# Expert weights turned by DMA transposes, and unread matmuls in TensorE's waits

## The edit

The weights are loaded in 32 units of 128 rows (768 columns: 512 of w1 and 256 of w2), split unturned into high and low float16 by ScalarE and VectorE in SBUF, and turned into W by one DMA transpose a unit (128 x 1536 float16). Two buffers hold raw, two hold the split units. The factor norm_w moves from the weights to the centring of the tokens. TensorE gets matmuls that nothing reads (`keep_warm`), and five gram tiles of the next batch go ahead of the turning of the tokens. One pad, whose place is fixed, goes ahead of the weights. The diff, cut:

```diff
-U_SCALE = 64.0
+U_SCALE = 16.0
...
-    FILLS = ((0, 2, 4), (5, 2, 5), (5, 2, 5), (5, 2, 11))
+    UNIT = O + D
+    UNITS = C * E
+    FILLS = ((0, 0, 1, 5), (2, 2, 1, 6), (2, 2, 1, 6), (2, 2, 0, 0))
...
+        weights_in = sb("weights_in", [P, 4 * UNIT])
+        raw = weights_in[:, 0:2 * UNIT].rearrange("p (r n) -> p r n", r=2)
+        natural = weights_in[:, 2 * UNIT:4 * UNIT].bitcast(F16).rearrange("p (r n) -> p r n", r=2)
...
# SyncE
-            with sp.Fori(1, E // 2) as k:
-                for r in range(2):
-                    load_expert(k * 2 + r, r)
+            def load_unit(n):
+                e, q = divmod(n, C)
+                w1_e = w1.rearrange("e (r c) h -> (e r) (c h)", c=2)
+                sp.dma_start(raw[:, n % 2, 0:O], w1_e[e * D + q * P:e * D + (q + 1) * P, :]).then_inc(
+                    raw_loaded[n % 2], 16)
+                w2_e = w2.rearrange("e d i -> (e d) i")
+                sp.dma_start(raw[:, n % 2, O:UNIT], w2_e[e * D + q * P:e * D + (q + 1) * P, :]).then_inc(
+                    raw_loaded[n % 2], 16)
+            def turn_unit(n):
+                e, q = divmod(n, C)
+                own = W[:, e * WE:(e + 1) * WE].rearrange("p (m q n) -> p m q n", q=C, n=P)
+                sp.wait_ge(w_low, n + 1)
+                sp.dma_start_transpose(own[:, :, q, :], natural[:, n % 2, :]).then_inc(w_turned[n % 2], 16)
...
+            pad(E * REGION)
+            for n in range(UNITS):
+                turn_unit(n)
+                if n + 2 < UNITS:
+                    load_unit(n + 2)
...
# ScalarE
             def high_weights(n):
-                act.wait_ge(w_turned, n + 1)
...
-                act.activation(to, bank[6 + n % 2][:, :], ACT.Copy, scale=scale).then_inc(w_high, 1)
+                act.wait_ge(raw_loaded[n % 2], 32 * (n // 2 + 1))
+                wait(act, w_turned[n % 2], 16 * (n // 2))
+                act.activation(natural[:, n % 2, 0:UNIT], raw[:, n % 2, :], ACT.Copy, scale=W_SCALE).then_inc(w_high, 1)
# squares_of, behind t_out and the variances of the first half:
+                for n in fills(i, 1):
+                    high_weights(n)
# front: the former slots 1 and 2 are now 2 and 3, in their old places
...
# TensorE
+            def keep_warm(n):
+                for _ in range(n):
+                    pe.matmul(bank[5][:, :], ones[:, :], ones[:, :].unsqueeze(1).to_broadcast([P, 4, P]),
+                              start=True, stop=True)
...
             def front(i):
                 next_batch = i + 1 < B
+                early = 5 if i else 0
                 attend(i)
-                for n in fills(i, 0):
-                    turn_weights(n)
+                if next_batch:
+                    gram_of(i + 1, range(early))
...
                 if next_batch:
-                    gram_of(i + 1, range(2))
+                    gram_of(i + 1, range(early, early + 2))
+                keep_warm(6)
                 ranks_of(2 * i)
                 if next_batch:
-                    gram_of(i + 1, range(2, TB))
+                    gram_of(i + 1, range(early + 2, TB))
...
-                if next_batch:
-                    pe.wait_ge(xnT_copied, TB // 2 * (i + 2))
-                for n in fills(i, 1):
-                    turn_weights(n)
                 for p in range(2):
                     route(2 * i + 1, p)
+                keep_warm(6)
                 if next_batch:
                     mixer_of(i + 1)
                 ranks_of(2 * i + 1)
...
-                for n in fills(i, 2):
-                    turn_weights(n)
+            keep_warm(14)
             gram_of(0, range(TB))
...
+            keep_warm(10)
             mixer_of(0)
...
# VectorE
-                dve.tensor_scalar(t_of(j), tile_x(i, j), x_mv[:, at, 0:1], None, ALU.subtract).then_inc(t_ready, 1)
+                dve.scalar_tensor_tensor(out=t_of(j), in0=tile_x(i, j), scalar=x_mv[:, at, 0:1], in1=norm_all[:, :],
+                                         op0=ALU.subtract, op1=ALU.mult).then_inc(t_ready, 1)
...
             def low_weights(n):
...
-                dve.scalar_tensor_tensor(out=low, in0=bank[6 + n % 2][:, :], scalar=scale, in1=high,
-                                         op0=ALU.mult, op1=ALU.subtract).then_inc(w_low, 1)
+                dve.scalar_tensor_tensor(out=natural[:, n % 2, UNIT:2 * UNIT], in0=raw[:, n % 2, :], scalar=W_SCALE,
+                                         in1=natural[:, n % 2, 0:UNIT], op0=ALU.mult,
+                                         op1=ALU.subtract).then_inc(w_low, 1)
# front: slot 1 between tokens_of(i, 0) and choose(2 * i), slots 2 and 3 in the places of the former 1 and 2;
# no weights are left behind the last batch
```

More of the change, by code:

```diff
@@ L96, in moe_block @@
     CHUNKS = 2 * B
-    W1PART = C * O
-    W2PART = C * D
-    WE = 2 * (W1PART + W2PART)
+    UNIT = O + D
+    UNITS = C * E
+    WPART = C * UNIT
+    WE = 2 * WPART
     SCORE_SCALE = float(D // HEADS) ** -0.5
@@ L103, in moe_block @@
     HALF = [range(TB // 2), range(TB // 2, TB)]
-    FILLS = ((0, 2, 4), (5, 2, 5), (5, 2, 5), (5, 2, 11))
-    assert sum(sum(of) for of in FILLS) == 3 * E and TB == 8 and B == 4
+    FILLS = ((0, 0, 1, 5), (2, 2, 1, 6), (2, 2, 1, 6), (2, 2, 0, 0))
+    assert sum(sum(of) for of in FILLS) == UNITS and TB == 8 and B == 4
     def fills(i, slot):
@@ L148, in moe_block @@
         gate_b_all = sb("gate_b_all", [P, E])
-        norm = sb("norm", [P, C])
-        norm_scaled = sb("norm_scaled", [P, C])
+        norm_all = sb("norm_all", [P, D])
         pow_half = sb("pow_half", [P, B * TB])
@@ L191, in moe_block @@
         stage = sb("stage", [P, TB, ROW])
-        raw1 = sb("raw1", [P, 2, C, O])
-        raw2 = sb("raw2", [P, 2, C, D])
+        weights_in = sb("weights_in", [P, 4 * UNIT])
+        raw = weights_in[:, 0:2 * UNIT].rearrange("p (r n) -> p r n", r=2)
+        natural = weights_in[:, 2 * UNIT:4 * UNIT].bitcast(F16).rearrange("p (r n) -> p r n", r=2)
         cum = sb("cum", [P, 2, E])
@@ L240, in moe_block @@
         gate_rows = gate_rows.bitcast(BF16)
-        gate_parts = raw1[:].rearrange("p r c n -> p (r c n)").bitcast(BF16)
+        gate_parts = weights_in[:, 0:N // 2].bitcast(BF16)
         assert 2 * E == P // 4 and gate_parts.shape[1] == N
         gate_quarters = gate_parts.rearrange("p (t q i e) -> p t q i e", q=4, i=2, e=E)
[L244 to L249, removed]
+        b2_f = weights_in[:, N // 2:N // 2 + D]
+        b2_parts = weights_in[:, N // 2 + D:N // 2 + D + D // 2].bitcast(BF16)
+        wv_raw = weights_in[:, 0:C * D].rearrange("p (c d) -> p c d", c=C)
+        wo_raw = weights_in[:, C * D:2 * C * D].rearrange("p (c d) -> p c d", c=C)
+        gate_raw = weights_in[0:E, 2 * C * D:2 * C * D + D]
+        bias_f = weights_in[0:E, 2 * C * D + D:2 * C * D + D + O]
         bank = [ctx.enter_context(nc.psum_tensor(f"bank{i}", [P, 512], F32)) for i in range(8)]
@@ L311, in moe_block @@
         staged = sem("staged")
-        w_turned = sem("w_turned")
+        w_turned = [sem(f"w_turned{i}") for i in range(2)]
         w_high = sem("w_high")
@@ L386, in _ @@
             sp.dma_start(gate_raw, gate_w).then_inc(setup_loaded, 16)
-            sp.dma_start(norm[:], norm_w.rearrange("(c p) -> p c", p=P),
-                         allow_slow_non_contiguous=True).then_inc(setup_loaded, 16)
+            sp.dma_start(norm_all[:], norm_w.partition_broadcast(P)).then_inc(setup_loaded, 16)
             sp.dma_start(gate_b_all[:], gate_b.partition_broadcast(P)).then_inc(setup_loaded, 16)
@@ L396, in _, with pad @@
             sp.wait_ge(bias_ready, 1)
[L398 to L404, removed]
-            for r in range(2):
-                load_expert(r, r)
+            def load_unit(n):
[11 more added lines that the diff above has]
+                sp.dma_start_transpose(own[:, :, q, :], natural[:, n % 2, :]).then_inc(w_turned[n % 2], 16)
+            def pad(at):
+                sp.dma_start(rows[bass.ds(at, T), :].rearrange("(r p) w -> p r w", p=P),
+                             zero_rows[:, :].unsqueeze(1).to_broadcast([P, 2, ROW])).then_inc(pads_written, 16)
+            for n in range(2):
+                load_unit(n)
             sp.wait_ge(zeros_ready, 1)
@@ L412, in _ @@
                              zero_rows[:, 0:D].unsqueeze(1).to_broadcast([P, N // P, D])).then_inc(sums_zeroed, 16)
-            with sp.Fori(1, E // 2) as k:
-                for r in range(2):
-                    load_expert(k * 2 + r, r)
+            sp.wait_ge(consts, 9)
+            pad(E * REGION)
[3 more added lines that the diff above has]
+                    load_unit(n + 2)
             sp.wait_ge(pad_ready, 1)
             pad_at = [sp.alloc_register(f"pad_at{n}") for n in range(LOADS)]
[L420 to L426, removed]
+            for first in range(0, E, LOADS):
+                sp.load(pad_at, pad_row[0:1, first:first + LOADS])
+                for n in range(LOADS):
+                    pad(sp.snap(pad_at[n], min_val=0, max_val=ROW_MAX))
```

(62 more changed lines are left out.)

## The computation

```python
# x: 4 x 1024 x 256 float32; attention over the 256 features, 32 heads in the scale only
def attn(x):
    q, k, v = x @ Wq, x @ Wk, x @ Wv
    scores = einsum('bes,bfs->bef', q.T, k.T) / sqrt(8)      # 256 x 256 per batch
    return swap(einsum('bef,bfs->bes', softmax(scores), v.T)) @ Wo

def ffn(x):                                                  # 16 experts, 4 for each token
    t = x * rsqrt(mean(x * x) + EPS) * norm_w
    logits = t @ gate_w.T + gate_b
    G = softmax of the 4 largest logits, 0 elsewhere
    h = einsum('mh,eoh->emo', t, w1) + b1                    # w1: 16 x 512 x 256
    a, b = minimum(h[..., ::2], 7), clip(h[..., 1::2], -7, 7)
    y = einsum('emi,edi->emd', a * sigmoid(1.702 * a) * (b + 1), w2) + b2   # w2: 16 x 256 x 256
    return x + einsum('me,emd->md', G, y)

x = x + layernorm(attn(layernorm(x)))
x = x + layernorm(ffn(layernorm(x)))
```

## The kernel as it stood

| what | value |
| --- | --- |
| median of three runs | 681.86 us |
| profiled execution | 681.95 us, its span 680.2 us |
| busy in the span | PE 548.2, VectorE 417.7, ScalarE 325.6, GpSimd 450.6 us |
| 160 to 222 us (one batch): busy, granted clock | PE 47.14, VectorE 31.83, ScalarE 27.32, GpSimd 36.09 us; 0.77 |
| same stretch, share of the DMA engines | 0.40 |
| 310 to 640 us (the steps): busy PE, granted clock | 315.60 us; 0.97 |
| TensorE waits for centred tokens (line 972) | 16.4 us in 10 waits, longest 5.5 |
| turning a weight part, line 1014, 192 matmuls | 37.7 us, idle before them 34.0 |
| float32 to float16, 128 x 512 in SBUF | ScalarE 629 ns (line 824), VectorE 693 ns (line 1520) |
| load of 512 KB of expert weights, issue to landing | 3.7 us |

### One profiled run, no edit

The page is one execution under the profiler, slowest core; times in us unless marked ns, Lnnn a source line. Parts: engine busy times, 40 slices in busy tenths (PEclk is TensorE's granted clock), DMA queues, the critical chain, the costliest instruction groups (busy, mean ns, idle before and its releaser), DMA issues.

```text
span 680.2 us, 14626 instructions
## 1 busy us (share of the span) xinstructions
PE 548.2 (81%) x3960; PEld 466.9 (69%) x3961; DVE 417.7 (61%) x1105; ACT 325.6 (48%) x766; POOL 450.6 (66%) x365
## 2 busy tenths in 40 slices
PE   4888669766967454189999999999999999984973
PEld 3667458655755353178888888888888888872752
DVE  6656635445563668047666666766676667666586
ACT  0355343535534433135555556555555555555573
POOL 2125637735673677618778887877888888785774
PEclk9899687766968555589999999999999999996897
DMA  8791352443253348879988899887898889802784
GB/s 290 253 356 63 117 170 88 146 150 98 96 182 132 113 153 285 269 125 134 121 117 120 130 135 133 127 118 112 117 134 129 124 127 125 118 1 52 245 281 165
DMA packets 165743, 101.23 MB, mean 149 GB/s; under 512 B 117168, under 2 KB 151360, under 8 KB 165712
## 3 DMA queue, kind: packets, MB, share of 16 engines
q1 hardware_dynamic: 136528, 65.16, 39.5%
q0 software_dynamic: 29184, 35.70, 27.3%
HBM read 26.57 MB, written 57.44 MB: 124 GB/s over the span
## 4 chain that ended last, share of the span: by engine, by line
PE 64%; DVE 12%; DMA 8%; ACT 6%; issue 4%; SPq 3%; POOL 2%; ACTq 0%; DVEq 0%; POOLq 0%
PE bank L1094 29%; PE bank L1120 15%; PE bank L900 5%; PE bank L910 5%; PE bank L962 4%; DMA W<-result_sums 3%; DVE W L1381 3%; DMA result_sums<-wvo,notes 3%; PE bank L981 2%; PE bank L1014 2%; SPq L425 2%; ACT area L638 1%; ACT square_out L673 1%; POOL W L616 1%; ACT W L729 1%
## 5 line engine op out<-in xcount | busy, mean ns | idle before, releaser
L595 POOL DMA_INDIRECT result_sums<-wvo,notes x160 | 260.7, 1629 | 77.3 <-ACT wvo L817 38.3
L1094 PE MATMUL bank<-area,W 128*128 128x256 f16 x1920 | 224.0, 274 | 17.1 <-DMA area<-expert_rows 16.7
L1094 PEld LDWEIGHTS bank<-area,W 128*128 x1920 | 187.7, 98 | 41.4 <-issue 18.4
L552 POOL DMA_INDIRECT expert_rows<-stage,row_i x128 | 127.5, 996 | 48.8 <-issue 35.5
L1120 PE MATMUL bank<-W,area 128*128 x960 | 118.0, 273 | 4.2 <-DVE area L1520 4.2
L1120 PEld LDWEIGHTS bank<-W,area 128*128 128x128 f16 x960 | 93.1, 98 | 17.4 <-issue 6.6
L817 ACT ACTIVATE wvo<-bank,notes 128x256 f32<-128x256 f32 x160 | 67.2, 472 | 70.6 <-DMA result_sums<-wvo,notes 65.5
L1520 DVE SCALAR_TENSOR_TENSOR area<-area 128x512 f16<-128x512 f32 x80 | 55.4, 693 | 63.2 <-ACT area L824 60.9
L833 ACT ACTIVATE area<-bank,wqk 128x256 f32<-128x256 f32 x160 | 67.1, 471 | 36.4 <-PE bank L1094 34.1
L824 ACT ACTIVATE area<-area 128x512 f16<-128x512 f32 x80 | 50.3, 629 | 54.4 <-DVE area L1539 51.4
L1532 DVE TENSOR_SCALAR area<-bank,wqk 128x256 f32<-128x256 f32 x160 | 69.8, 477 | 1.3
(11 more groups left out here) (169 smaller groups left out, 628.6 us busy)
## 6 DMA issues: line engine op xcount, KB each, us to landing
raw<-in_L_ffn_w SPq DMA_DIRECT2D x16, 512.0 KB, 3.7
result_sums<-zero_rows SPq DMA_DIRECT2D x2, 4096.0 KB, 23.2
W<-result_sums SPq DMA_DIRECT2D x32, 256.0 KB, 5.0
expert_rows<-zero_rows SPq DMA_DIRECT2D x17, 288.0 KB, 5.2
X<-in_L_attn_x SPq DMA_DIRECT2D x8, 512.0 KB, 7.9
raw<-in_L_ffn_w SPq DMA_DIRECT2D x16, 256.0 KB, 4.2
out<-W SPq DMA_DIRECT2D x8, 512.0 KB, 3.6
result_sums<-wvo,notes POOLq DMA_INDIRECT x160
```

The lines of the kernel that those rows point to most:

```text
L552: pool.indirect_dma_start(rows, bass.IndirectOffsetOnAxis(ap=row_i[:, i % 2, j * TOP + k:j * TOP + k + 1], axis=0), stage[:, j, :], None). ...
L595: pool.indirect_dma_start(sums[c % 2], bass.IndirectOffsetOnAxis(ap=notes[:, c, r, NOTE_TOKEN:NOTE_TOKEN + 1].bitcast(U32), axis=0), y_t[: ...
L1094: last = pe.matmul(to[:, f * T:(f + 1) * T], W[:, bass.ds(at + (w_part * W1PART + h * O + half * D + f * P), P)], utp[:, c, 2 * u_part + h ...
```

## Timing with the edit

New time over old: 1.0106, so slower.

The changed kernel takes 690.44 us (median of 13 runs), the kernel before 683.12 us in the same comparison: ratio 1.0106, 95% interval 1.0071 to 1.0142, so slower by about 1%. The profiled execution of the changed kernel took 689.71 us, its span is 687.9 us.

What follows compares the result with a forecast made beforehand. Up to about 290 us the prediction took a chain of waits between engines, not one engine, as the bound. It summed 39 + 13 - 25 + 5 = 32 us gained, giving 650 us, 624 to 686 in 8 of 10 cases.

Steps and rivals of the forecast that it cites:

- I leave 25 us of that on the chain: In each batch, six units in a row hold up ScalarE and VectorE; 25 us counted as a loss.
- The weights off TensorE (39 us): Up to about 290 us, the old turning of the weights leaves TensorE's work on the chain; 39 us gained.
- the early gram (13 us): Five of eight gram tiles of the next batch move into TensorE's wait for centred tokens; 13 of 16 us counted.
- The pads, 5 us: After the last weights, pads may start about 14 us earlier, but GpSimd's scatters run to 279 us; 5 us gained.
- The unread matmuls, not counted: In TensorE's waits, matmuls that nothing reads may give a few us through a higher clock; not counted.
- The forecast's rival, 695 us: In the batches, two units take 12 us, eleven 66 us, ScalarE stands behind them; kernel 695 us; slower overall given 0.18.

## Looking back

### Why the prediction was wrong

The forecast was 650 us, faster than before; measured were 690.4 us beside 683.1, slower by about 1%.

**Main cause.** The change frees TensorE of the weights, but makes ScalarE and VectorE, which work in program order, wait for DMA round trips in the middle of a batch's chain. Ten of a batch's eleven units (128 rows of weights each: loaded, split by ScalarE and VectorE, turned by DMA) stand in one run, six of them ahead of the squares of attention and eight ahead of the centred tokens. They come 3.9 us apart, with the DMA engines at a share of 1.00 (0.39 in the same stretch before). From attention to the turning of the centred tokens a batch takes 32 to 36 us instead of 17, and TensorE's waits for these tokens are 81.8 us in all instead of 16.4. With the same traffic, but with ScalarE and VectorE splitting a constant so that they need not wait for a transfer, that stretch took 17 to 21 us and the kernel 645.1 us: the waiting costs 45 us. With the weights turned by TensorE as before, and of the change only the early gram tiles and the unread matmuls, it took 667.9 us.

**The step that failed: "I leave 25 us of that on the chain".** The forecast put two units at some 9 us and the eleven of a batch at 50, found that this fits under a batch of 62 us, and left 25 us for six units in a row. The parts of it were close: the two halves of a split took 0.84 and 0.96 us (forecast 0.95 and 1.05), a turn of twelve blocks landed after 4.9 us (5 to 7), and two units took 8.1 and 8.7 us at the start of the run (9). The fault was to set the 50 us against a batch of 62 us, as if the units were spread over it. They are not: in batch 2, in the 23 us before the run's first turn, SyncE's queue turns a single unit, and eight of the run's ten units fall between attention and the turning of the centred tokens. That stretch became 50.3 us longer in three batches, twice the term. Of the 39.7 us by which the forecast (32 us less) missed the two spans (7.7 us more), 25.3 lie in this term.

**The weights off TensorE (39 us) and the early gram (13 us).** Right in direction and too large: the other stretches up to the last turning of tokens became 41.1 us shorter, not 52, and these 41.1 contain what the unread matmuls gave. One error is in the count: the forecast took five gram tiles in three batches, 16 us, but the kernel moves them in two (TensorE's timeline has them at 78.96 and 139.74 us alone), 11 us by the same reckoning. The early gram and the unread matmuls without the DMA turning were together worth 15 us (6 to 18).

**The pads, 5 us.** Close: from the turning of batch 3's tokens to the first step the kernel is 5.7 us shorter, and as forecast it is GpSimd's scatters, not the pads, that end last there. The pads came 5.6 us earlier against the first step, not the 14 us of the forecast.

**The unread matmuls, not counted.** They are worth about 6.6 us: without them the changed kernel took 697.1 us.

**The forecast's rival, 695 us.** It let a turn land in 7 us with the load waiting behind it, two units take 12 us, and ScalarE stand in its order behind them. The mechanism, ScalarE standing behind units, was right. That 695 us came so close is in part luck: its pace of 6 us a unit was too slow (3.9), and it still set eleven units against a batch instead of ten in one run against one stretch of it.

**What sets the pace.** This is shown only in part. Four buffers instead of two gained 17 us by two more units that need no wait, but left the pace at 3.7 us; there SyncE's queue was idle 0.6 us in all and issued the rest of the time. Half the bytes of the turn brought the pace to 3.5 us and gained 13 us; there the queue was idle 6.9 of 24.3 us, waiting for splits. The same load of 256 KB held the queue 0.91 us in the median with the change and 0.57 us with half the bytes, where the DMA share was 0.80, so the long issues look like full DMA engines and not like the queue's own limit; no run separates the two. Loading ahead of the turn on the queue gained nothing (four runs, 686.3 to 697.7 us). Neither the buffers nor the bytes alone set the pace.

**Left open.** 4.2 us of the 7.7 us between the two spans lie behind the first step, where ScalarE waits 82.4 us instead of 65.5 for scatters into the sums. In the profiles of the five variants of the change that turn the weights by DMA, the first step to the end took 391 to 397 us; where TensorE turns them (the kernel before, and the kernel before with the early gram and the unread matmuls) it took 389 and 388. The tiles' and scatters' instructions are the same; why they differ was not tried. Nor was a kernel that spreads the ten units over the places of a batch.

### What to carry to other kernels

A transfer that fits a stage on average can still stop it: lay the units against the places in each engine's program order where they stand, and count how many of them stand in a row ahead of something that the chain needs. Before work moves from a computing engine to the DMA, add its engine time to what the DMA engines carry in the stretch where it will run, not over the stage. And where two limits lie close together, an experiment that removes one may show only the distance to the other.

### What the runs showed of the hardware

- A DMA transpose of 128 x 1536 float16 from SBUF to SBUF cost, as an estimate, 2.46 us of all 16 engines: the hardware queue's share rose from 39.5% of 680.2 us to 50.5% of 687.9, 78.7 us for 32 turns, and half a turn cost half of it (45.7% of 674.2 us, 39.3 us less). The estimate counts in whatever the turns stretched the queue's other packets by; GpSimd's queue took 196 us instead of 186 for the same packets. It is 393,216 bytes in 2.46 us, 160 GB/s. The Trainium skill, DMA: Bandwidth & Descriptors, section Latency and other measured facts, gives a transpose 261 GB/s where its middle dimension is not contiguous. The 160 GB/s here, with scatters and loads beside the turns, is well under that.
- The scatters, which GpSimd issues, landed after a median of 2.5 us before and 4.2 us with the turns on SyncE's queue. The Trainium skill says in DMA: Bandwidth & Descriptors, section Issuing engines are not separate DMA queues, that DMAs of all issuing engines run on the same 16 DMA engines and interleave; this trace agrees, and with half of every turn the median was 3.6 us.
- Issues were longer where the DMA engines were full. A turn held SyncE's queue 1.43 us at least and up to 3.06 with the share at 1.00 in the run; half a turn held it 1.22 to 1.39 at 0.80. The load of 256 KB, the same in both, held it 0.91 us in the median and up to 1.54, against 0.57 and up to 0.92.
- Unread matmuls in TensorE's waits paid, although the stretches of six in the batches are 1.5 to 2.7 us each (fourteen and ten more stand at the start): about 6.6 us, with the granted clock at 0.78 instead of 0.72 in 98 to 160 us.
